# Routing the second batch from its own copy of x, a new order of the first loads, and matmuls before x arrives

## The edit

Batch 1 gets its own copy of x (`x1_raw`, `x1_hi`, `x1_lo`, in memory that `h` and `hf` use later), loaded as 2 MB behind W tile 3 and split during base(0). route(1) moves from behind gateup(0) to behind base(0), on PE, ACT and DVE. x of batch 1 is still loaded and split a second time for base(1). PE starts with 14 matmuls of zeros into bank 7, and `arrive` interleaves route(0) with mains(0, 0) in two halves; W tile 0 is split in halves for it, its low part on DVE. The load order is x chunks 0 to 3, W tile 0, x chunks 4 to 7, W tiles 1 and 2, `bt_raw` (now on SP), gate/up 0, W tile 3, x of batch 1, then W tiles 4 to 7. `bt_lo` moves from DVE to POOL. In all batches `turn` moves behind mains 2, the first loras behind mains 3, and ACT's cast of W tile 4 ahead of `hgT_hi`. Gateup(0) uses its bank sets in the order 2, 3, 0, 1, and its step 2 waits for `s_hg` of batch 1.

```diff
@@ buffers and banks @@
+        x1_hi = sb("x1_hi", 8, [P, KC, T], F32R)
+        x1_raw = sb("x1_raw", 24, [P, KC, T], F32)
+        x1_lo = sb("x1_lo", 24, [P, KC, T], F32R)
+        idle = sb("idle", 40, [P, T], F16)
+        def bank_set(n):
+            return (n + 2) % SETS if n < MC else n % SETS
@@ SP @@
-            for k in range(KC):
-            for o in range(W_SLOTS):
-                load_w(0, o)
+            for k in range(KC // 2):
+                load_x0(k)
+            load_w(0, 0)
+            for k in range(KC // 2, KC):
+                load_x0(k)
+            load_w(0, 1)
+            load_w(0, 2)
+            sp.dma_start(bt_raw[:], BT).then_inc(d_bt, 16)
             load_gu(0, 0)
-            for o in range(W_SLOTS, OC):
+            load_w(0, 3)
+            sp.dma_start(x1_raw[:], xT[1]).then_inc(d_x1, 16)
+            for o in range(4, OC):
                 load_w(0, o)
@@ PE @@
+            def warm(count):
+                pe.wait_ge(s_idle, 1)
+                for _ in range(count):
+                    MM(banks[:, 7, :], idle[:, 0:P], idle[:], start=True, stop=True)
+            def arrive():
+                for half in range(2):
+                    ks = range(half * KC // 2, (half + 1) * KC // 2)
+                    pe.wait_ge(s_arlo, 2 + half)
+                    for k in ks:
+                        pe.wait_ge(s_xlo, k + 1)
+                        route_step(k, x_hi, x_lo)
+                    pe.wait_ge(s_w0lo, half + 1)
+                    for k in ks:
+                        mm = main_step(0, 0, k)
+                mm.then_inc(s_main, 1)
             def turn(b):
                 pe.wait_ge(s_hg, b + 1)
+                if b == 1:
+                    pe.wait_ge(s_sg, MC - 1)
             def mains(b, o):
-                pe.wait_ge(s_wlo, c + 1)
+                pe.wait_ge(s_wlo, c)
-                    n = MC * b - 2 + o // 2
+                    n = MC * b - (4 if b == 1 else 2) + o // 2
+                if b == 1 and o == 0:
+                    pe.wait_ge(s_xlo, 2 * KC)
             def base(b):
                 for o in range(OC):
-                    mains(b, o)
-                    if o == 1:
+                    if b or o:
+                        mains(b, o)
+                    if o == 2:
                         turn(b)
-                    if o == 2:
+                    if o == 3:
                         lora(b, 0)
                         lora(b, 1)
-                    if o >= 2:
+                        lora(b, 2)
+                    if o >= 3:
                         lora(b, o)
             def gateup(b):
+                    if m == 2:
+                        if b:
+                            pe.wait_ge(s_o, OC * b)
+                        else:
+                            pe.wait_ge(s_hg, 2)
-            route(0)
+            warm(14)
+            arrive()
             base(0)
+            route(1)
             for b in range(NB):
                 gateup(b)
                 if b + 1 < NB:
-                    route(b + 1)
+                    if b:
+                        route(b + 1)
                     base(b + 1)
                 down(b)
@@ DVE @@
+            def w0_low(half):
+                dve.wait_ge(s_w0hi, half + 1)
+                ks = slice(half * KC // 2, (half + 1) * KC // 2)
+                V.tensor_tensor(w_lo[:, 0, ks], w_raw[:, 0, ks], w_hi[:, 0, ks].bitcast(F32),
+                                ALU.subtract).then_inc(s_w0lo, 1)
             (base, b == 1)
-                    late_split(0, 4)
-                route(b)
-                if b == 1:
-                    late_split(4, 10)
+                    late_split(0, 10)
+                else:
+                    route(b)
             (base, b == 0)
+                    if b == 0 and 2 <= o < 6:
+                        x1_low(2 * o - 4)
+                        x1_low(2 * o - 3)
+            V.memset(idle[:], 0.0).then_inc(s_idle, 1)
             ar_low(0) x_low(0) x_low(1) ar_low(1)
+            x_low(2) x_low(3) w0_low(0) w0_low(1)
+            for k in range(4, KC):
                 x_low(k)
-            V.tensor_tensor(bt_lo[:], bt_raw[:], bt_hi[:].bitcast(F32), ALU.subtract).then_inc(s_btlo, 1)
             setup()
             base(0)
             settle(0)
+            route(1)
@@ ACT @@
-            act.dma_start(bt_raw[:], BT).then_inc(d_bt, 16)
             (base, b == 1)
-                    late_high(0, 5)
-                route(b)
-                if b == 1:
-                    late_high(5, 8)
+                    late_high(0, 7)
+                else:
+                    route(b)
                 w_high(b, 3)
                 if b == 1:
-                    late_high(8, 11)
+                    late_high(7, 11)
+                w_high(b, 4)
                 turned_high(b)
-                w_high(b, 4)
+            x_high(0, 2) x_high(0, 3) w0_high(0) w0_high(1)
+            for k in range(4, KC):
                 x_high(0, k)
-            w_high(0, 0)
+            w_high(0, 1)
+            w_high(0, 2)
             act.wait_ge(d_bt, 16)
             S.copy(bt_hi[:], bt_raw[:]).then_inc(s_bthi, 1)
-            w_high(0, 1)
-            w_high(0, 2)
             base(0)
             settle(0)
+            route(1)
@@ POOL @@
+            w_low(0, 1)
+            w_low(0, 2)
+            pool.wait_ge(s_bthi, 1)
+            G.tensor_tensor(bt_lo[:], bt_raw[:], bt_hi[:].bitcast(F32), ALU.subtract).then_inc(s_btlo, 1)
+            for o in range(3, OC):
                 w_low(0, o)
```

More of the change, by code:

```diff
@@ L247, in _, with route_step @@
             MM = nc.tensor.matmul
+            def warm(count):
+                pe.wait_ge(s_idle, 1)
+                for _ in range(count):
+                    MM(banks[:, 7, :], idle[:, 0:P], idle[:], start=True, stop=True)
+            def route_step(k, hi, lo):
+                for t in range(TT):
+                    MM(banks[:, t, 0:2 * RC], hi[:, k, t * P:(t + 1) * P],
+                       ar[:, k].rearrange("p a c -> p (a c)"), start=(k == 0), stop=False,
+                       skip_group_check=True)
+                    mm = MM(banks[:, t, 0:RC], lo[:, k, t * P:(t + 1) * P], ar[:, k, 0],
+                            start=False, stop=(k == KC - 1), skip_group_check=True)
+                if k == KC - 1:
+                    mm.then_inc(s_route, 1)
             def route(b):
-                if b:
+                if b > 1:
                     pe.wait_ge(s_sg, MC * b - 2)
@@ L254, in route @@
                 for k in range(KC):
[L255 to L267, removed]
+                    if b == 1:
+                        pe.wait_ge(s_x1lo, k + 1)
+                        route_step(k, x1_hi, x1_lo)
+                    else:
+                        pe.wait_ge(s_xlo, KC * b + k + 1)
+                        route_step(k, x_hi, x_lo)
[5 more added lines that the diff above has]
+                        pe.wait_ge(s_xlo, k + 1)
+                        route_step(k, x_hi, x_lo)
+                    pe.wait_ge(s_w0lo, half + 1)
+                    for k in ks:
+                        mm = main_step(0, 0, k)
+                mm.then_inc(s_main, 1)
             def turn(b):
@@ L275, in turn, with main_step @@
                 mm.then_inc(s_tr, 1)
+            def main_step(b, o, k):
+                bank = banks[:, base_bank(o), :]
+                i = (OC * b + o) % W_SLOTS
+                MM(bank, w_hi[:, i, k, :], x_hi[:, k, :], start=(k == 0), stop=False, skip_group_check=True)
+                MM(bank, w_hi[:, i, k, :], x_lo[:, k, :], start=False, stop=False, skip_group_check=True)
+                return MM(bank, w_lo[:, i, k, :], x_hi[:, k, :], start=False, stop=False, skip_group_check=True)
             def mains(b, o):
                 c = OC * b + o
-                pe.wait_ge(s_wlo, c + 1)
+                pe.wait_ge(s_wlo, c)
                 if o >= 4:
@@ L288, in mains @@
                         pe.wait_ge(s_hf, n + 1)
-                bank = banks[:, base_bank(o), :]
-                i = c % W_SLOTS
+                if b == 1 and o == 0:
+                    pe.wait_ge(s_xlo, 2 * KC)
                 for k in range(KC):
-                    MM(bank, w_hi[:, i, k, :], x_hi[:, k, :], start=(k == 0), stop=False, skip_group_check=True)
-                    MM(bank, w_hi[:, i, k, :], x_lo[:, k, :], start=False, stop=False, skip_group_check=True)
-                    mm = MM(bank, w_lo[:, i, k, :], x_hi[:, k, :], start=False, stop=False, skip_group_check=True)
+                    mm = main_step(b, o, k)
                 mm.then_inc(s_main, 1)
@@ L405, in x_low, with x1_low @@
                 V.tensor_tensor(x_lo[:, k], x_raw[:, k], x_hi[:, k].bitcast(F32), ALU.subtract).then_inc(s_xlo, 1)
+            def w0_low(half):
[3 more added lines that the diff above has]
+                                ALU.subtract).then_inc(s_w0lo, 1)
+            def x1_low(k):
+                dve.wait_ge(s_x1hi, k + 1)
```

(34 more changed lines are left out.)

14 lines of the change are left out of this document (7 added, 7 removed).

## The computation

```python
# x: (8, 256, 1024) f32, handled as 4 "batches" of 512 tokens; E = 8 experts, R = 16, M = 3584
base   = x @ W.T                                   # 1024 -> 1024, f32
logits = x @ Wr.T + 5 * one_hot(language_id)       # 8 logits per token
gates  = softmax over the top 2 logits, put at their experts
h      = x @ A.T                                   # (8 experts x 16) per token
y      = base + 2 * (h * gates) @ B                # "lora" part
out    = x + (silu(y @ Wgate.T) * (y @ Wup.T)) @ Wdown.T
```

## Baseline

| | |
|---|---|
| three runs | 1417.75, 1419.32, 1419.48 us; median 1419.32 |
| profiled execution | 1419.35 us, of which the span of the trace is 1417.6 us |
| PE busy | 1397.2 us, 99% of the span |
| DVE, ACT, POOL busy | 380.2, 250.2 and 112.3 us |
| mean DMA rate | 93 GB/s |

### One profiled run, no edit

The page is one execution under the profiler, slowest core; times in us unless marked ns, Lnnn a source line. Parts: engine busy times, 40 slices in busy tenths (PEclk is TensorE's granted clock), DMA queues, the critical chain, the costliest instruction groups (busy, mean ns, idle before and its releaser), DMA issues.

```text
span 1417.6 us, 15074 instructions
## 1 busy us (share of the span) xinstructions
PE 1397.2 (99%) x6512; PEld 724.0 (51%) x6512; DVE 380.2 (27%) x577; ACT 250.2 (18%) x376; POOL 112.3 (8%) x75
## 2 busy tenths in 40 slices
PE   7989999999999999999999999999999999999999
PEld 6834444675444444468544444447844444444444
DVE  6144444586111222231311222222131122222111
ACT  4121111243001222212200122221210011111000
POOL 3201101030000110103000011100200000000000
PEclk9999999999999999999999999999999999999999
DMA  5143222221423322312242332231134222223232
GB/s 179 45 148 103 91 75 74 82 90 56 153 89 126 104 90 74 103 41 87 81 145 85 129 113 80 74 127 30 60 112 137 71 75 75 75 74 112 73 114 73
DMA packets 53058, 132.09 MB, mean 93 GB/s; under 512 B 6144, under 2 KB 6144, under 8 KB 52608
## 3 DMA queue, kind: packets, MB, share of 16 engines
q1 hardware_dynamic: 52272, 130.05, 28.0%
q10 hardware_dynamic: 720, 1.09, 0.2%
HBM read 122.72 MB, written 8.39 MB: 92 GB/s over the span
## 4 chain that ended last, share of the span: by engine, by line
PE 95%; DVE 3%; DMA 1%; ACT 0%; issue 0%; SPq 0%; POOL 0%; ACTq 0%; DVEq 0%
PE banks L365 27%; PE banks L343 26%; PE banks L342 26%; PE banks L292 3%; PE banks L293 3%; PE banks L294 3%; PE banks L329 1%; PE banks L331 1%; PE banks L262 1%; DMA w_raw<-W 1%; PE banks L304 1%; PE banks L306 1%; PE banks L305 1%; DVE h L511 0%; PE banks L265 0%
## 5 line engine op out<-in xcount | busy, mean ns | idle before, releaser
L342 PE MATMUL banks<-y_hi,gu_ring 128*128 128x512 f16 x1728 | 655.4, 379 | 0.0
L343 PE MATMUL banks<-y_lo,gu_ring 128*128 128x512 f16 x1728 | 655.1, 379 | 0.0
L365 PE MATMUL banks<-h,down_ring 128*128 128x512 f16 x1792 | 387.5, 379 | 0.0
L365 PEld LDWEIGHTS banks<-h,down_ring 128*128 128x128 f16 x1792 | 175.0, 98 | 211.6 <-issue 0.8
L342 PEld LDWEIGHTS banks<-y_hi,gu_ring 128*128 128x128 f16 x1728 | 168.9, 98 | 204.4
L343 PEld LDWEIGHTS banks<-y_lo,gu_ring 128*128 128x128 f16 x1728 | 169.0, 98 | 203.6
L688 ACT ACTIVATE sg<-banks,sc 128x512 f32<-128x512 f32 x112 | 76.9, 687 | 595.3 <-PE banks L343 308.2
L553 DVE SCALAR_TENSOR_TENSOR work<-banks,sc,sg 128x512 f32<-128x512 f32 x84 | 63.1, 751 | 404.5 <-PE banks L343 385.0
L740 POOL TENSOR_TENSOR w_lo<-w_raw,w_hi 128x1024 fp32r<-128x1024 f32 x32 | 78.9, 2467 | 354.2 <-ACT w_hi L624 354.2
L646 ACT ACTIVATE h<-work 128x512 f16<-128x512 f32 x84 | 52.8, 629 | 290.5 <-DVE work L553 290.5
L292 PE MATMUL banks<-x_hi,w_hi 128*128 128x512 f32 x256 | 100.9, 394 | 0.0
(11 more groups left out here) (82 smaller groups left out, 506.8 us busy)
## 6 DMA issues: line engine op xcount, KB each, us to landing
gu_ring<-Wg SPq DMA_DIRECT2D x112, 256.0 KB, 2.7
gu_ring<-Wu SPq DMA_DIRECT2D x112, 256.0 KB, 3.0
down_ring<-Wd SPq DMA_DIRECT2D x32, 896.0 KB, 5.2
w_raw<-W SPq DMA_DIRECT2D x32, 512.0 KB, 3.7
xr<-xT SPq DMA_DIRECT2D x32, 256.0 KB, 5.4
outT<-o_sb SPq DMA_DIRECT2D x32, 256.0 KB, 4.9
x_raw<-xT SPq DMA_DIRECT2D x3, 2048.0 KB, 9.1
x_raw<-xT SPq DMA_DIRECT2D x8, 256.0 KB, 7.3
```

The source lines that it names most:

```text
L342: MM(bank, gu_ring[:, slot, side, k, :], y_hi[:, k, :], start=(k == 0), stop=False)
L343: mm = MM(bank, gu_ring[:, slot, side, k, :], y_lo[:, k, :], start=False, stop=(k == KC - 1))
L365: mm = MM(bank, down_ring[:, slot, m, :], h[:, m, part, :], start=(m == 0), stop=(m == MC - 1))
```

## Forecast, written ahead of the run

PE was taken as the bound, so only its idle and slow-clock time could be won. Start 6.1, settle 7.7 and base(1) 3.5 sum to 17.3 us, from 1419.35 to 1402.0 us; range 1400.0 to 1406.0.

## Measured

The edit saved 1.1% of the run time.

The changed kernel takes 1403.08 us (median of 4 runs, 1402.56 to 1403.23) against 1418.72 (4 runs, 1417.75 to 1419.48): a ratio of 0.9889, 95% interval 0.9872 to 0.9907. That is 15.6 us less; 17.3 were forecast, and the time lies inside the range given.

What follows compares the result with a forecast made beforehand.

Steps and rivals of the forecast that it cites:

- Dummies: Start: 14 matmuls of zeros while PE waits for x raise the clock before route(0); gain 2.9 us.
- Load order and arrive: Start: with route(0) and mains 0 interleaved, PE idles 0 to 0.8 us in the route; 0.3 us loss taken.
- Turn of batch 0 behind mains 2: First turn: moved one mains later, PE no longer waits for hg; gain 3.5 us.
- third rival: First turn: hg late through the shared DVE/POOL port; costs 0.8 us, 2.5 with a clock drop; chance 0.07.
- Tile 4 behind x1: Base(0): W tile 4 loads behind x1's 2 MB, yet hgT_lo comes at 35.1, 2.4 us before the first lora.
- slower rival: Base(0): x1's load delays W tile 4, hgT_hi and the first lora; chance 0.05, of which 0.03 slower than before.
- route(1) behind base(0): Settle of batch 0: route(1) fills PE's gap and keeps the clock up; gain 7.7 us.
- Base(1): Base of batch 1: PE's wait for hgT_lo and the slow clock behind it go; gain 3.5 us.
- The first: Rival, start: the slow clock stays or falls in a gap of arrive; costs 1.7 to 3.1 us; chance 0.13.
- The second: Rival, base(1): PE waits again, on tile 3's low part or hgT_lo; costs 3.5 us; chance 0.13.

Runs made afterwards that it cites:

- e7: The changed kernel with the ids' load behind bt and all of x ahead of W tile 0 (no interleaving): 1401.34 us.
- e2: The changed kernel with the 4 KB load of the ids issued behind bt, on SP instead of ACT: 1401.19 us.
- e1: The changed kernel without its 14 matmuls of zeros: 1403.26 us.
- e8: e2 with the split of the second half of the lora weights moved behind x chunks 2 and 3 on ACT and DVE: 1401.36 us.
- e9: e8 without the 14 matmuls of zeros: 1404.17 us.
- e5: The changed kernel with route(1) back behind gate/up of batch 0 and no second copy of x: 1409.85 us.
- e10: e5 with 21 matmuls of real operands filling the gap behind base(0): 1407.88 us.
- e4: The changed kernel with turn and first loras one mains earlier, and ACT's hgT_hi ahead of W tile 4, in batches 1 to 3: 1407.27 us.
- e11: The changed kernel again, unedited, on the chip of e7 and e10: median 1402.92 us.
- e3: The changed kernel with all 8 chunks of x ahead of W tile 0 in loads, splits and PE's list (no interleaving): 1402.60 us.

## Looking back

### Why the prediction was right, and where it was off

The mechanism was right at the settle, in base(1) and at the turn, and the time lies inside the range. At the start one term was mis-sized, and two that were added up are not independent. The 0.5 us more that base(1) gave hide part of that.

- *Dummies, 2.9 us.* Their work is done: route(0) runs at full clock from 7.22, against 3.1 us lost before. But they start at 1.17 and take 4.72 us, not 6.0, since the clock rose after about 3 us, not 6. That was luck in part: in the other profiled runs they take from 4.64 (e7) to 6.07 us (e2). And the sum added this term to that of the load order, while in this kernel they earn 0.2 to 0.3 (e1), for the saving is spent waiting; in e8 they earn 2.8 (e9).
- *Load order and arrive, 0.3 us lost.* This is the mis-sized term: it measured 1.6 us of waits, not 0.3. PE ended chunk 2, the third of the first half's four, at 10.26, waited 1.41 us for chunk 3, then 0.17 for tile 0's low half, and mains 0 ended at 22.46, not at 20.5. (Of these 2.0 us the waits are 1.3; the rest is a start 0.1 later, and 0.6 for work that takes 13.7 us in the pieces that it is cut into and was priced at 13.1.) The prediction let chunk 3 land at 7.5 to 8.8, since bt "no longer shares those first 9 us". It landed near 10.2, later than before, because with the ids' load issued early the rate there was 205 and 266 GB/s; with it late it is 391 and 403 (e7). Such a dip stood in the trace of before too, 232 GB/s from 8 to 10 us, behind chunk 3, and the sum took a mean rate of 330 over it. Without bt ahead of it the ids' load is issued at 2.12 instead of 2.61 us and the dip begins some 2 us sooner; that the one comes of the other is argued, not tested. And the interleaving is worth nothing: e7 equals e2.
- *Turn of batch 0 behind mains 2, 3.5 us.* Right: no wait, 2.5 us to spare. POOL's blocking was seen (1.47 and 2.57 us for small operations), but it cost less than in the third rival, as the setup was done at 16.9, when POOL had just begun. Start in all: 4.5 us measured, 6.1 forecast. Mains 0 ends 0.9 us sooner than before (22.46 against 28.78 less one mains of 5.44, 23.34), where 2.6 were forecast; the turn gives the other 3.6.
- *Tile 4 behind x1.* Right: hgT_lo was ready at 35.3 (forecast 35.1). The slower rival never came near. Its largest price was mis-added: four landing times instead of one are 27.3 us more, which by its own rule gives 1427, not 1422.
- *route(1) behind base(0), 7.7 us.* Right in place and size: 7.7 by the two timelines. Undoing it costs 6.9 in the medians (e5), of which 5.0 are the gap (e10) and 2.0 the slow clock.
- *Base(1), 3.5 us.* Measured 4.0, and hgT_lo was there at T+20.5 (forecast T+20). It is the later turn, with the loras behind it, that does it (e4).
- *The rivals.* The first, a clock that falls in a gap of arrive, is real but rare: one of the eight runs of this kernel is 1.6 us longer, and its profile shows it. The second and the third did not come.

### What to carry to other kernels

A slow clock and a late transfer at the same place hide each other: an edit against one alone can measure as nothing and be worth microseconds once the other is gone, so test them together. Before filling or reordering the first transfers, look at the rate in slices of a microsecond or two, and try tiny transfers that spread over all partitions behind the large ones that something waits for. Independent work of the next stage was the best filler of the serial gap here: it won back the idle time and the slow clock at once (6.9 us), where dummies won back the clock alone (2.0 us, e10).

### What was not expected of the hardware

- A load of 4 KB spread over 128 partitions, issued on ACT behind the lora weights, went with a transfer rate of 172 and 228 GB/s in two windows of 2 us, against 391 and 403 with it on SP behind the large loads (e3, e7).
- The clock fell behind waits of 1.07 us (e11) and 1.5 us (e3) at the start, and did not behind waits of 1.41 us there (the changed kernel) and 3.6 us. The length of the last wait alone does not tell.
- After the first matmul full clock came after 4.4 us in e1 and e9, and after 6.2 us before. With dummies first it varied from run to run, as their durations of 4.64 (e7), 4.72 (the changed kernel), 5.08 (e11) and 6.07 us (e2) show: by an estimate from 0.427 us for a slow one and 0.2155 for a fast one, some 3 us in the first two and nearly 6 in e2.
- Beside a POOL subtraction some of DVE's operations were held up and others not: one on 128x4 elements took 1.47 us instead of 0.17, the four MAX8 just before it 0.78 as ever, both while POOL made bt_lo.

The fastest versions measured are e2, e7 and e8, 1401.2 to 1401.4 us: the changed kernel with the ids' load behind bt, 1.6 us below it in its second timing, and with a narrower spread for e7 and e8 (0.2 us).
